# Transposing z by VectorE's blocks and DRAM in place of TensorE's transposes, in a kernel on one core

**Trace summary.** How to read it: one execution, slowest core, us unless ns; L and a number is a source line. 1 busy time by engine, 2 the same in 40 slices (tenths; PEclk the granted TensorE clock), 3 DMA queues, 4 the chain that set the end, 5 groups by cost and what they waited for, 6 DMA issues and landing times.

```text
span 1063.6 us, 16037 instructions
## 1 busy us (share of the span) xinstructions
PE 1051.0 (99%) x5306; PEld 801.6 (75%) x5306; DVE 639.7 (60%) x1323; ACT 559.8 (53%) x1476; POOL 442.7 (42%) x399
## 2 busy tenths in 40 slices
PE   7999999999999999999999999999999999999999
PEld 5444578878888888888888888888888888864444
DVE  6864631577568648756864775687477568754211
ACT  6644124657457546745654674566567456524310
POOL 1444100573544537354543635454363535224320
PEclk9999999999999999999999999999999999999999
DMA  9311043521303222030222204022220205000001
GB/s 369 166 61 65 0 158 94 178 79 31 119 0 80 77 72 79 26 125 1 80 64 86 79 21 129 1 80 54 96 78 23 80 1 185 18 1 1 0 20 60
DMA packets 36808, 78.19 MB, mean 74 GB/s; under 512 B 2144, under 2 KB 27488, under 8 KB 32640
## 3 DMA queue, kind: packets, MB, share of 16 engines
q1 hardware_dynamic: 36736, 77.28, 21.8%
HBM read 66.52 MB, written 10.75 MB: 73 GB/s over the span
## 4 chain that ended last, share of the span: by engine, by line
PE 96%; DVE 2%; DMA 1%; ACT 0%; issue 0%; SPq 0%; ACTq 0%; DVEq 0%
PE bank_u L1291 33%; PE bank_t L1291 20%; PE bank_g L1346 8%; PE bank_d L540 7%; PE bank_u L343 7%; PE bank_d L1291 6%; PE bank_g L343 5%; PE bank_g L843 4%; PE bank_g L1353 3%; PE bank_d L343 2%; DMA raw<-in_w_gate 1%; PE bank_t L154 1%; PE bank_u L862 0%; DVE q_lo L1239 0%; DVE wq_lo L1226 0%
## 5 line engine op out<-in xcount | busy, mean ns | idle before, releaser
L1134 POOL TENSOR_TENSOR rot_sin<-rot_sin,rotary_and_mask 128x512 f32<-128x512 f32 x80 | 104.3, 1306 | 153.6 <-ACT rot_sin L1168 153.6
L1247 DVE SCALAR_TENSOR_TENSOR prob<-bank_d,stats,prob 128x128 f32<-128x128 f32 x384 | 105.6, 341 | 51.2 <-PE bank_d L1291 43.4
L1262 DVE SCALAR_TENSOR_TENSOR z<-bank_g,rinv,z 128x128 f32<-128x128 f32 x256 | 72.0, 343 | 59.3 <-POOL rinv L1151 58.5
L1291 PE MATMUL bank_u<-wo_hi,z_t_hi 128*128 128x512 f32 x256 | 103.0, 402 | 0.0
L1291 PE MATMUL bank_u<-wg_hi,ax_hi 128*128 128x512 f32 x256 | 102.8, 401 | 0.0
L1291 PE MATMUL bank_t<-ax_hi,wq_hi 128*128 128x512 f32 x256 | 101.0, 395 | 0.1
L1291 PE MATMUL bank_u<-wg_hi,ax_lo 128*128 128x512 f32 x256 | 100.1, 391 | 0.0
L1291 PE MATMUL bank_u<-wo_hi,z_t_lo 128*128 128x512 f32 x256 | 100.0, 391 | 0.0
L1291 PE MATMUL bank_t<-ax_hi,wq_lo 128*128 128x512 f32 x256 | 99.7, 390 | 0.0
L1291 PE MATMUL bank_t<-ax_lo,wq_hi 128*128 128x512 f32 x256 | 99.7, 389 | 0.0
L1291 PE MATMUL bank_u<-wg_lo,ax_hi 128*128 128x512 f32 x256 | 99.7, 389 | 0.0
(11 more groups left out here) (162 smaller groups left out, 2529.4 us busy)
## 6 DMA issues: line engine op xcount, KB each, us to landing
g_rows<-g_rows_dram SPq DMA_DIRECT2D x32, 512.0 KB, 5.3
raw_qo<-in_w_q SPq DMA_DIRECT2D x8, 1024.0 KB, 8.1
raw_g<-in_w_g SPq DMA_DIRECT2D x8, 1024.0 KB, 4.9
raw_qo<-in_w_o SPq DMA_DIRECT2D x8, 1024.0 KB, 4.8
ternary<-q SPq DMA_DIRECT2D x3, 1408.0 KB, 4.9
q<-ternary SPq DMA_DIRECT2D x3, 1408.0 KB, 9.4
v_by_head<-v_tiles SPq DMA_DIRECT2D x16, 256.0 KB, 2.3
v<-v_by_head SPq DMA_DIRECT2D x8, 512.0 KB, 4.9
```

Of the source, the lines that this page charges most:

```text
L1134: pool.tensor_tensor(rot_b[:, n % 2, :], rot_b[:, n % 2, :], sin, ALU.mult).then_inc(sin_done.sem, 1)
L1247: last = dve.scalar_tensor_tensor(out=p, in0=s_bank[n % 2][:, h * P:(h + 1) * P], scalar=dt(g, 2 * b + kc, h), in1=p, op0=ALU.mult, op1=AL ...
L1262: last = dve.scalar_tensor_tensor(out=zt, in0=y_bank[:, h * D:(h + 1) * D], scalar=rinv[:, n, h:h + 1], in1=zt, op0=ALU.mult, op1=ALU.mult)
L1291: last = pe.matmul(out, a(k)[i], b(k)[j], start=k == k_range[0] and n == 0, stop=k == k_range[-1] and n == 2)
```

**Timings so far.**

- time, median of 3 runs: 1066.63 us (1065.44 to 1067.11)
- the profiled execution: 1065.58 us, span 1063.6 us
- busy: TensorE (PE): 1051.0 us, 99%
- busy: VectorE (DVE): 639.7 us, 60%
- busy: ScalarE (ACT): 559.8 us, 53%
- busy: GpSimd (POOL): 442.7 us, 42%
- DMA: 78.19 MB, mean 74 GB/s
- chain that ended last: PE 96%, DVE 2%, DMA 1%

**Task.**

```python
x = x + 0.5 * ffn(layernorm(x))
x = x + attention(layernorm(x))
x = x + 0.5 * ffn(layernorm(x))

def ffn(h):                               # inner size 1376; each weight is rounded to -1, 0, 1 times its mean
    return bitlinear(bitlinear(h, w_gate) * bitlinear(h, w_up), w_down)

def attention(h):                         # 32 heads of 128, 8 key heads; chunks of 128 tokens with a decay
    ...
    y = (y_intra + y_inter).reshape(B, L, H * D)      # per head, from q, k, v and the decay
    y = y / rms(y, per head) * gnorm_w
    gate = h @ Wg.T
    y = y * (gate * sigmoid(gate))                    # called z in the kernel
    return y @ Wo.T
```

**Patch.** TensorE's four transposes of a z tile are gone. VectorE transposes z within blocks of 32x32 into `z_blocks` (which lies in the place of `z_hi`); one DMA stores this in DRAM, four DMAs read it back with the blocks exchanged into one buffer `z_landed`, and ScalarE and VectorE split it from there. z has three slots in place of four, the y bank is doubled (`y_bank[n % 2]`), the lists of all engines are written anew and the prologue is longer, and FFN2's first ternary weight is loaded within the last group, where TensorE also does the first two of FFN2's gate products (F0, F1). The diff, cut to its core:

```diff
...
+    def early_gate(self, pe, i):
+
+        pe.wait_ge(self.norm.lo_done.sem, self.norm.lo_done.now(0, HEADSTART))
+        self.product(pe, 0, 0, i, self.gate_bank[i], self.gate_ready)
...
-        pe.wait_ge(norm.lo_done.sem, norm.lo_done.now(0, HEADSTART // 2))
-        product(0, 0, 0, 0, head_gates[0], None, slice(0, HALF // 2), piece)
-        pe.wait_ge(norm.lo_done.sem, norm.lo_done.now(0, HEADSTART))
-        product(0, 0, 0, 0, head_gates[0], self.gate_ready, slice(HALF // 2, HALF))
-        for i in range(1, GATE_LEAD):
+        if self.first:
+            pe.wait_ge(norm.lo_done.sem, norm.lo_done.now(0, HEADSTART // 2))
+            self.product(pe, 0, 0, 0, head_gates[0], None, slice(0, HALF // 2), piece)
+            pe.wait_ge(norm.lo_done.sem, norm.lo_done.now(0, HEADSTART))
+            self.product(pe, 0, 0, 0, head_gates[0], self.gate_ready, slice(HALF // 2, HALF))
+        for i in range(1 if self.first else EARLY_GATES, GATE_LEAD):
...
 PROLOGUE = {
-    "tensor": steps("R0 R1 R2 R3 G0 R4 R5 G1 R6"),
-    "scalar": steps("W1 R0 R1 K0 R2 E0"),
-    "vector": steps("W1 C0 C1 A0 A1 L0 C2 L1 A2 C3"),
-    "gpsimd": steps("R0 R1 M0 M1"),
-    "sync": steps(""),
+    "tensor": steps("R0 R1 R2 G0 R3 G1 R4 R5 R6 R7 S0 S1 Y0 S2 G2 S3 Y1 S4 R8 G3 Y2 S5"),
+    "scalar": steps("W1 R0 R1 K0 R2 G0 K1 R3 E0 E1 K2 R4 G1 K3 R5 E2 K4 K5 R6 R7 Y0 E3 K6 W3"),
+    "vector": steps("W1 C0 C1 A0 A1 L0 C2 L1 A2 G0 C3 A3 L2 C4 G1 L3 A4 C5 A5 L4 L5 C6 P0 A6 P1 P2 Y0 C7 L6 Z0 A7 P3 P4 "
+        "Y1 C8 G2 P5"),
+    "gpsimd": steps("R0 R1 M0 R2 R3 M1 R4 R5 R6 M2 R7"),
+    "sync": steps("G0 K0 Q0 R0 V0 O0 R1 R2 Z0"),
 }
 ORDER = {
     "tensor": steps(
-        "R7 S0 S1 G2 Y0 S2 S3 R8 S4 Y1 G3 R9 S5 T0 Y2 G4 T1 G5 Y3 S6 S7 O0 S8 Y4 O1 S9 T2 S10 Y5 G6 G7 T3 S11 Y6 O2 "
-        "T4 O3 T5 R0+ R1+ Y7 R2+ O4 T6 O5 T7 N0- N1- R3+ O6 N2- O7 N3- G0+ R4+ R5+ R6+ G1+"),
+        "R9 G4 Y3 O0 G5 R0+ S6 S7 O1 Y4 G6 G7 S8 R1+ S9 O2 Y5 S10 R2+ O3 S11 Y6 G0+ R3+ O4 G1+ R4+ Y7 N0- N1- "
+        "R5+ O5 N2- N3- R6+ R7+ S0+ S1+ O6 F0- F1- Y0+ S2+ O7 G2+ S3+ Y1+ S4+ R8+ G3+ Y2+ S5+"),
     "scalar": steps(
-        "K1 R3 W3 K2 G0 R4 K3 R5 E1 R6 K4 K5 R7 G1 E2 Y0 E3 G2 K6 E4 E5 Y1 R8 G3 K7 T0 R9 Y2 K8 G4 T1 E6 K9 Y3 E7 "
-        "G5 E8 W0+ Y4 W1+ E9 E10 Y5 T2 E11 G6 G7 T3 Y6 T4 W2+ R0+ T5 R1+ E0+ Y7 T6 K0+ R2+ T7 N0- N1- N2- N3-"),
+        "Y1 E4 E5 R8 G2 G3 K7 T0 Y2 E6 W0+ R9 G4 K8 T1 Y3 K9 G5 W1+ E7 E8 Y4 T2 G6 E9 W2+ R0+ R1+ E10 T3 E11 "
+        "G7 Y5 T4 K0+ R2+ G0+ K1+ Y6 R3+ T5 E0+ E1+ K2+ R4+ Y7 N0- N1- G1+ K3+ R5+ T6 N2- N3- E2+ K4+ K5+ R6+ "
+        "T7 R7+ Y0+ E3+ K6+ W3+"),
     "vector": steps(
-        "L2 A3 C4 L3 A4 C5 A5 G0 L4 L5 P0 P1 C6 C7 A6 P2 Y0 G1 L6 A7 P3 P4 G2 G3 Y1 C8 L7 T0 A8 C9 P5 Y2 A9 L8 L9 "
-        "G4 P6 T1 Y3 G5 P7 P8 Y4 X0 P9 X1 P10 T2 Y5 G6 P11 T3 G7 Y6 T4 X2 W1+ X3 C0+ B0- B1- T5 C1+ Y7 B2- T6 N0- N1- "
-        "X4 N2- A0+ D0- X5 A1+ T7 B3- D1- X6 N3- D2- L0+ C2+ L1+ A2+ C3+ X7 D3-"),
+        "G3 Z1 T0 L7 A8 C9 G4 Y2 A9 L8 Z2 T1 L9 X0 B0- G5 P6 Y3 X1 B1- Z3 P7 T2 W1+ Y4 G6 P8 P9 C0+ C1+ Z4 T3 "
+        "G7 X2 B2- P10 Y5 A0+ Z5 A1+ L0+ C2+ X3 B3- T4 L1+ A2+ G0+ C3+ P11 Y6 A3+ Z6 N0- T5 L2+ X4 N1- C4+ "
+        "G1+ L3+ A4+ C5+ Y7 A5+ Z7 N2- N3- D0- L4+ L5+ T6 D1- X5 D2- D3- C6+ P0+ A6+ T7 X6 P1+ P2+ X7 Y0+ C7+ "
+        "L6+ Z0+ A7+ P3+ P4+ Y1+ C8+ G2+ P5+"),
     "gpsimd": steps(
-        "R2 R3 R4 R5 R6 M2 W3 Y0 M3 R7 M4 Y1 R8 M5 Y2 R9 Y3 Y4 M6 M7 Y5 M0+ Y6 N0- N1- W0+ W2+ R0+ R1+ Y7 N2- N3- M1+"),
-    "sync": steps("R0 R1 K0+ O0 G0+ V0 R2 Q0+ R3"),
+        "Y0 M3 M4 Y1 W3 R8 Y2 R9 W0+ Y3 M5 M6 M7 Y4 W2+ R0+ R1+ Y5 N0- N1- M0+ R2+ Y6 N2- N3- R3+ M1+ R4+ Y7 "
+        "R5+ R6+ M2+ R7+"),
+    "sync": steps(
+        "G0+ R3 T0 K0+ Z1 Q0+ T1 Z2 T2 Z3 R0+ T3 Z4 T4 F0- Z5 T5 Z6 T6 V0+ O0+ Z7 R1+ R2+ T7 Z0+"),
 }
 NR = 2 + 2 * REP
+SQ = 32
+NZ = 2
+ZR = 3
+NSQ = P // SQ
 BLOCKS = ((0, 0), (0, 1), (1, 1))
...
-    z = sb("z", [P, 4, REP, D])
-    z_hi, z_lo = sb("z_t_hi", [P, 2, REP, P], F32R), sb("z_t_lo", [P, 2, REP, P], F32R)
+    z = sb("z", [P, ZR, REP, D])
+    z_hi, z_blocks = both("z_t_hi", [P, NZ, REP, P], "z_t_hi_f32")
+    z_lo = sb("z_t_lo", [P, NZ, REP, P], F32R)
+    z_blocks = [z_blocks[:, n, :, :].rearrange("p h t -> p (h t)") for n in range(NZ)]
+    z_landed = sb("z_landed", [P, REP * D])
+    z_t = z_landed[:, :].rearrange("p (t h) -> p h t", h=REP)
...
-    rot_bank, mul_bank, s_bank, (y_bank, z_bank) = banks["t"], banks["u"], banks["d"], banks["g"]
+    rot_bank, mul_bank, s_bank, y_bank = banks["t"], banks["u"], banks["d"], banks["g"]
...
+        z_dram = nc.dram_tensor("z_blocks", [NZ, P, REP * D], F32, kind="Internal").ap()
...
+    def z_slot(g, n):
+
+        m = g * NT + n
+        return m % NZ, m // NZ + 1
+
+    def slot_free(eng, g, n):
+
+        m = g * NT + n - NZ
+        if m >= 0:
+            eng.wait_ge(mul_ready.sem, mul_at("O", m // NT, m % NT) + 1)
...
+            elif what == "F":
+                until(sp, rot_ready, g + 1, 0)
+                sp.dma_start(q[0][:, :, :].rearrange("p a b -> p (a b)"), ternary[0]).then_inc(q_loaded[0], 16)
+            elif what == "Z":
+                slot, use = z_slot(g, n)
+                until(sp, blocks_done, g, n + 1)
+                sp.dma_start(z_dram[slot, :, :], z_blocks[slot]).then_inc(z_written[slot], 16)
+            elif what == "T":
+                slot, use = z_slot(g, n)
+                sp.wait_ge(z_written[slot], 16 * use)
+                until(sp, zlo_done, g, n)
+                for j in range(NSQ):
+                    sp.dma_start(z_landed[j * SQ:(j + 1) * SQ, :].rearrange("c (i n) -> c i n", i=NSQ),
+                                 z_dram[slot, :, j * P:(j + 1) * P].rearrange("(i c) n -> c i n", i=NSQ)
+                                 ).then_inc(z_read[slot], 16)
...
-                until(act, zt_ready, g, n - 3)
-                act.activation(z[:, n % 4, :, :].rearrange("p h e -> p (h e)"), mul_bank[m % 2][:, :], ACT.Tanh,
+                until(act, blocks_done, g, n + 1 - ZR)
+                act.activation(z[:, (g * NT + n) % ZR, :, :].rearrange("p h e -> p (h e)"), mul_bank[m % 2][:, :], ACT.Tanh,
...
-                until(act, zt_ready, g, n + 1)
-                if n >= 2:
-                    act.wait_ge(mul_ready.sem, mul_at("O", g, n - 2) + 1)
-                elif g:
-                    act.wait_ge(mul_ready.sem, mul_at("O", g - 1, NT + n - 2) + 1)
-                act.activation(z_hi[:, n % 2, :, :].rearrange("p h i -> p (h i)"), z_bank[:, :], ACT.Copy,
+                slot, use = z_slot(g, n)
+                act.wait_ge(z_read[slot], 16 * NSQ * use)
+                act.activation(z_hi[:, slot, :, :], z_t, ACT.Copy,
                                scale=gnorm[:, 0:1]).then_inc(zhi_done.sem, 1)
...
+                slot, _ = z_slot(g, n)
+                until(dve, z_done, g, n + 1)
+                slot_free(dve, g, n)
+                dve.transpose(out=z_blocks[slot].rearrange("p (j a h) -> p j h a", j=NSQ, h=REP),
+                              in_=z[:, (g * NT + n) % ZR, :, :].rearrange("p h (j c) -> p j h c", j=NSQ)).then_inc(blocks_done.sem, 1)
             elif what == "T":
+                slot, _ = z_slot(g, n)
                 until(dve, zhi_done, g, n + 1)
-                dve.scalar_tensor_tensor(out=z_lo[:, n % 2, :, :].rearrange("p h i -> p (h i)"),
-                                         in0=z_bank[:, :], scalar=gnorm[:, 0:1],
-                                         in1=z_hi[:, n % 2, :, :].rearrange("p h i -> p (h i)").bitcast(F32),
+                dve.scalar_tensor_tensor(out=z_lo[:, slot, :, :], in0=z_t,
+                                         scalar=gnorm[:, 0:1],
+                                         in1=z_hi[:, slot, :, :].bitcast(F32),
                                          op0=ALU.mult, op1=ALU.subtract).then_inc(zlo_done.sem, 1)
...
-                until(pe, z_done, g, n)
+                until(pe, z_done, g, n - 1)
                 mine = [(m, kc) for m, (kc, c) in enumerate(BLOCKS) if c == qc]
                 for h in range(REP):
                     for m, kc in mine:
-                        last = pe.matmul(y_bank[:, h * D:(h + 1) * D], prob[:, b % 2, m, h, :],
+                        last = pe.matmul(y_bank[n % 2][:, h * D:(h + 1) * D], prob[:, b % 2, m, h, :],
                                          v[:, 2 * b + kc, :], start=m == mine[0][0], stop=m == mine[-1][0])
                 last.then_inc(y_ready.sem, 1)
-            elif what == "T":
-                until(pe, z_done, g, n + 1)
-                until(pe, zlo_done, g, n)
-                for h in range(REP):
-                    last = pe.transpose(z_bank[:, h * P:(h + 1) * P], z[:, n % 4, h, :], ident[:, :])
-                last.then_inc(zt_ready.sem, 1)
             elif what == "O":
                 if n == 0:
                     until(pe, lo_done["o"], g, 1)
@@ -1359,12 +1409,17 @@
                 mul_free(m)
                 until(pe, zhi_done, g, n + 1)
```

(65 more changed lines are left out.)

**Outcome.** Change in run time: +1.5%.

The changed kernel takes 1082.59 us (median of four runs, 1080.11 to 1084.64) against 1066.87 us before in the same session: a ratio of 1.0149, 95% interval 1.0124 to 1.0174. It is 15.7 us slower; 22 us faster had been forecast. The profiled execution took 1084.64 us with a span of 1082.7 us.

A forecast was written before the change was run, and what follows sets the result against it. The prediction took TensorE to bound the kernel. From 1066.6 us it took 28.2 for the transposes and added 6 for waits and queueing, giving 1044.4 us; it predicted 1044 us, range 1036 to 1060.

The forecast's parts named there:

- 2 us of queueing: Outside the last group, z's transfers queue behind loads, costing 2 us in the whole kernel.
- TensorE sets the time: Between 500 and 600 us TensorE is busy for all of 100 us, VectorE for 67.7, ScalarE for 59.4.
- four transposes hold its queue for 0.44 us, 28.2 us in all: Taking each z tile's four transposes out of TensorE's queue saves 64 x 0.44 = 28.2 us.
- From the y products to the split z it takes some 10.8 us: z's way: 4.0 us until finished, 0.7 transpose, 4.6 through DRAM, two times 0.74 for the split.
- The way is hidden in the steady order: Nine products of about 2.8 us stand between Y6 and O6, tile 6's y and output products, covering z's way.
- A store or a read-back is about 2.3 us: For each z tile, 256 KB go to DRAM and come back, each way taking about 2.3 us.
- An operation on z of 128x512 takes about 0.7 us: VectorE's new transpose was estimated at 0.7 us, since the operation on z of that size takes 0.74.
- The clock stays full: The profile before, 500 to 600 us, had the full 2.4 GHz granted; no slower clock entered the sum.
- The last group waits 4 us: Without the next group's work, Y6 to O6 has only about 9 us and tiles share one landing buffer: 4 us.
- VectorE goes from 68% of a stretch to about 75%: The new transposes, 64 x 0.7 = 45 us, raise VectorE's busy share of a stretch from 68% to about 75%.
- 6 given back: Time lost again: 4 us of waits in the last group and 2 us for transfers queueing behind loads elsewhere.
- The way to a slower kernel: Transfers and VectorE's operations come late in every group, 8 x 4.5 = 36 us, about 1074 us; slower given 0.15.

**Why the prediction was wrong.**

The main cause: in each of the first seven of the eight groups the way of z's last tile, tile 7, through DRAM is slowed by two 512 KB loads that the DMA queue issues between the tile's store and its read-back, and TensorE waits 3.0 to 4.0 us for it ahead of the output product. With these two loads moved behind the read-back, and nothing else, the kernel took 1049.9 us against 1082.6 changed and 1066.8 before. So the change as a whole lost 15.7 us where its TensorE work alone would have won. The step that failed is that z's way is hidden in the steady groups, which the sum put at nothing but 2 us of queueing.

A second cause works on the same chain: the operations on z read or write with a step of 16 bytes and are slower for it. Made dense, with the loads left where they are, they took the kernel to 1063.0 us. Either edit alone would thus have undone the loss, and the two together gave 1044.6 us.

Point by point:

- *TensorE sets the time, and four transposes hold its queue for 0.44 us, 28.2 us in all.* Right. With the trip through DRAM left out and every order kept, a group took 89.8 us against 93.5 before, and the kernel 1044.1 us: 22.7 faster, with 8.3 us of waits left in the last group.
- *From the y products to the split z it takes some 10.8 us.* This step failed. For tile 7 it took 19.6 us: z was finished 6.0 us after the products and not 4.0, since its last input was ready at 488.0 us and VectorE, with rotary work ahead of it in its list, came to it at 490.1; 1.7 us passed until the store's issue and not 0.7; 9.6 us from there to the split and not 4.6; the split took 2.35 us and not 1.5. With the loads moved the 9.6 us were 5.5, still 0.9 over the estimate, and that was hidden.
- *The way is hidden in the steady order, as nine products of 2.8 us stand between the y products of tile 6 and its output product.* This is where the sum went wrong: the wrong tile was measured. Tile 7 has only 16.6 us of TensorE work for the same way (485.21 to 501.84 us in the trace). 10.8 us would have fitted there too; 19.6 did not, and the difference of 3.0 us is the wait in the trace (2.95).
- *A store or a read-back is about 2.3 us.* Right as a median (2.0 and 2.2 us), wrong for tile 7, whose reads landed after 5.4 us with the loads ahead of them and 2.0 us without. The sum had 2 us for queueing in the whole kernel; it was 32.7 us together with what hung on it. The reads' packets started 3.4 us after the first issue behind the loads, and 0.9 us without them. The Trainium skill (DMA: Bandwidth & Descriptors, section Queues, rings and completion order) says that each DMA engine consumes its ring's descriptors in order. By that rule a short transfer waits for the bulk issued ahead of it, and the late start of the packets agrees; once started they also shared the engines with the loads for 2.5 us.
- *An operation on z of 128x512 takes about 0.7 us.* Right for dense operands: 0.70 to 0.75 us. The change reads z_landed and writes z_blocks with a step of 16 bytes, and there the three took 1.10, 1.12 and 1.22 us. Made dense alone they took the kernel from 1082.6 to 1063.0 us, but they are worth only 5.3 us once the loads are out of the way. The Trainium skill (SBUF — State Buffer, section Door 1: The DMA port swizzle) says that SBUF works in lines of 16 bytes and that an access which goes to a new line pays; the trace agrees, with 1.5 to 1.7 times the duration.
- *The clock stays full.* This was assumed without being said or priced. Behind six of the seven waits the granted clock fell from 2.4 to 1.2 GHz for some microseconds, which cost 1.6 to 2.2 us each, some 10 us in all. Together with 23.0 us of waits that is 33 us, what moving the loads was worth (32.7).
- *The last group waits 4 us.* Mis-sized: its waits are 10.8 us in the changed kernel, and 11.1 with the loads moved. 2.3 of them hang on a weight load ahead of tile 5's store (3.7 us of wait became 1.4 when it was moved). Without the way through DRAM 8.3 us are still there, and 7.2 with the loads moved and dense operations. So most of it is not the transfers'; that it comes from the order of VectorE's steps, where the next group's filler work is missing, is likely but was not tried.
- *VectorE goes from 68% of a stretch to about 75%.* Near: 76.5% from 500 to 600 us with the loads moved. That includes the longer operations; with them dense it was 71.5%.

Taken term by term the changed kernel gives 1066.9 - 28.2 + 23.0 + 10 + 10.8 = 1082.5 us, against 1082.6 measured; it is a rough account, as it leaves out 2.8 us of waits that the kernel before had and mostly lost. The forecast (28.2 won, 6 given back, 1044 us) is close to the kernel with the loads moved and dense operands, 1044.6 us, and to the one without the trip, 1044.1 us. That is partly luck: these still wait 7 to 8 us in the last group, more than the 6 given back, and make up for it elsewhere, in part by losing the waits that the kernel before had. The way to a slower kernel had been named (transfers late in every group because they share a queue with loads, 4.5 us each, 1074 us) and was given 15 in 100; it is what happened, with 3.3 us of wait and mostly 1.6 us of slow clock in each of seven groups, and another 10.8 us of waits in the last. The steps of the queue's new list, `Z7 R1+ R2+ T7`, stood in the diff, and they alone would have shown which tile to measure.

**What to carry to other kernels.**

When work goes off the busiest engine onto a chain through other engines and DRAM, walk the chain for the tile with the least cover, not a middle one, and read what the DMA queue's list puts between its store and its read-back. Issue a short transfer that something waits for ahead of bulk loads that nobody needs soon. Price a wait of the matrix engine with the slower clock that can follow it (here 1.6 to 2.2 us on top of 3 to 4), and an operand with a step of 16 bytes at 1.5 to 1.7 times its dense duration.

**What the runs showed of the hardware.**

- Four reads of 64 KB landed 5.4 us after their issue with 1 MB of loads issued just ahead, and 2.0 us without; a store of 256 KB issued 2.5 us behind a load of 1.4 MB landed 4.8 us after its issue, and 2.0 us after it without that load.
- In the changed kernel idle times of TensorE of 2.95 to 3.98 us were followed by a granted clock of 1.2 GHz in six of seven cases (24 matmuls in 7.14 to 7.78 us), and one of 3.01 us was not (5.54 us). In the profiled execution with dense operands, none of seven idle times of 1.77 to 2.27 us was (5.54 to 5.57 us); but in the last group one of 2.02 us was, with the loads moved and the operands dense, and one of 2.01 us was not, with dense operands alone. So in these traces the length of the idle time alone does not tell whether the clock falls.
- A VectorE transpose of 128x512 fp32 in blocks of 32x32 takes 703 ns with a dense output and 1094 ns with a step of 16 bytes. A ScalarE copy that reads with that step takes 1216 ns in place of 723, a VectorE operation 1121 in place of 746.
